# Pair stage of a four-layer graph network on one core: field products and one-hots merged, TensorE's and ScalarE's step written out by hand

## The chip, the core and the metric

The kernel runs on one NeuronCore of a Trainium2 chip. The metric is the device time of one execution in microseconds. Three executions of the kernel before took 3742.89, 3745.66 and 3747.49 us; the median, 3745.66 us, is the time before.

## What is computed

A graph has 6250 nodes with 64 features and 200000 edges, sorted by destination. Four graph layers follow each other, each with a residual sum and a layer norm. The change touches what the first layer does together with the building of the tables that all four layers use:

```python
msg  = x[src]
agg  = segment_sum(msg, dst, num_segments=N)          # N = 6250
deg  = segment_sum(ones, dst, num_segments=N)
mean = agg / maximum(deg, 1.0)[:, None]
sage(x) = mean @ Wn + bn + x @ Wr
h   = relu(sage1(x) + x @ Wl1 + bl1)
out = sage2(h) + h @ Wl2 + bl2
x   = layernorm(x + out)
```

The other layers (a normalised sum, a cosine-weighted sum and an attention with a softmax over each node's edges) come later in the program and are the same before and after.

## The kernel before, in words

The nodes are cut into NB = 49 blocks of P = 128. The pair stage (`pairs_sp`, `pairs_pool`, `pairs_act`, `pairs_pe`, `pairs_dve`) turns the edge list into dense tables: for each destination block it sorts its edges into slots, one column of slots per source block, makes one-hots of source row and destination row for each of the 49 pairs of blocks, and multiplies them on TensorE into a 128 x 128 matrix of edge counts. These counts are stored for later layers (`AD`), and at once multiplied with the features. The one-hots are stored too (`OND`, `OSD`).

The stage is a software pipeline of `LAST` = 53 steps. In step t five destination blocks are in work (`at_step`): j = t is ranked, jb = t - 1 is sorted into slots, e = t - 2 has its slots copied out, i = t - 3 is counted and aggregated, d = t - 4 goes through the dense layer. Each engine runs its own written program; the engines meet only in semaphores. A step has NG4 = 13 places n, and each engine's program says what it does at each place:

- VectorE (`pairs_dve`): `sources` (L734, L739: one-hots of the source block), `ranks` (L744: two reductions for each half), `rank_hots` (L753: one-hots of the rank, 128 x 2304), `fields` (L758: eight products for each half, one field each, 128 x 882), `slots` (L764, L767: copies out of PSUM), `hots` (L781: one-hots of the rows, for each of 7 groups of 7 pairs one instruction for the source, one for the destination, 128 x 896) and the dense layer's `dense` (L789 to L804).
- TensorE (`pairs_pe`): `offsets` (L597), `runs` (L612 to L615, two halves), `records` (L586), `slots` (L630, two halves of 54 matmuls), `count` (L642, 13 groups of up to four 128-column matmuls into one of two banks), `use` (L655, as many 193-column matmuls) and `dense` (L667 to L679).
- ScalarE (`pairs_act`): `records` (L508), the offsets' copy (L562, semaphore `off_ev`), the other half of the slots' copy (L559, `slot_ea`), `count`'s copy of a bank to SBUF (L546, `ev4`, with the store to `AD`), and `dense` (L515 to L536, the last with two DMA issues).
- SyncE stores the one-hots after `hot8`, two transfers for each group; a group's buffer (`NHB` = 3) is written again when both stores (`hot_st`) and the counts that read it are done. POOL fetches the records of block j.

Two waits matter below. `runs(j, 0)` waits for `off_ev`, and VectorE's sum of the layer's output (`dense`, L801, semaphore `x_in`) waits for `t_out`, the end of a chain TensorE - ScalarE - TensorE - ScalarE that begins with the transpose at L667. Both are in the written order of the engines: an engine that waits holds back everything that stands behind the wait.

The field products broadcast one number for each edge over 49 source blocks. The layout of a field record is (field, column, 2):

```python
def fields(j, h, f0, f1):
    for f in range(f0, f1):
        ins = dve.tensor_tensor(FR[h][:, :, f, :, :], OH[j % 2][:, HC * h:HC * h + HC, :, :],
                                bc(L_[j % NL][:, 2 + f, HC * h:HC * h + HC, :].unsqueeze(2), [P, HC, NB, 2]), ALU.mult)
```

Of the kernel before, what the change touches and what calls it, by code (L numbers as in the profile page):

```python
# [14 lines left out]
P = 128  # L15
# [38 lines left out]
def gnn_kernel(nc, x, src, dst, eattr, ew, ew2, W1n, b1n, W1r, Wl1, bl1, W2n, b2n, W2r, Wl2, bl2,  # L54
               W2g, b2g, dcoef, cpar, spar, W3, watt, bias3, out):
    with ExitStack() as ctx:
# [366 lines left out]
        L_ = [t.bitcast(BF16).rearrange("p (f c k) -> p f c k", f=NF, k=2) for t in (part(o2, 180), part(o2 + 180, 180), EDG[:, 9180:9360])]  # L423
        NL = len(L_)
# [16 lines left out]
        OS = [EDG[:, 4730 + 448 * i:4730 + 448 * i + 448].bitcast(BF16).rearrange("p (c r) -> p c r", r=P) for i in range(NHB)]  # L441
        OD = [EDG[:, 6074 + 448 * i:6074 + 448 * i + 448].bitcast(BF16).rearrange("p (c r) -> p c r", r=P) for i in range(NHB)]
# [3 lines left out]
        sdb = [EDG[:, 8958 + 98 * i:9056 + 98 * i].bitcast(BF16).rearrange("p (s j k) -> p s j k", s=2, k=2) for i in range(2)]  # L446
# [48 lines left out]
        def pairs_act(act):  # L495
# [56 lines left out]
            for t in range(LAST):  # L552
# [3 lines left out]
                for n in range(NG4):  # L556
                    if e is not None and n == 1:
                        act.wait_ge(slot_ev.at, e + 1)
                        slot_ea.by(act.activation(E3[:, e, 2:4, :].rearrange("p f j -> p (f j)"), ps[3][:, 2 * NB:4 * NB], ACT.Copy))  # L559
                    if j is not None and n == 0:  # L560
                        act.wait_ge(off_mm.at, j + 1)
                        off_ev.by(act.activation(offb, ps[2][0:CP, 256:256 + NB], ACT.Identity, bias=sc[0:CP, 40:41]))  # L562
                    if j is not None and j + 1 < NB and n == 8:
                        records(j + 1)
                    if i is not None and n >= 2:
                        count(i, n - 2)
                    if d is not None:
                        dense(d, n)
                if i is not None:
                    count(i, NG4 - 2)  # L570
                    count(i, NG4 - 1)
# [7 lines left out]
        def pairs_pe(pe):  # L579
# [103 lines left out]
            for t in range(LAST):  # L683
                j, jb, e, i, d = at_step(t)
                for n in range(NG4):
                    if j is not None:
                        if n == 0:
                            offsets(j)
                        elif n in (1, 5):
                            runs(j, (1, 5).index(n))  # L690
                        elif n == 7 and j + 1 < NB:
                            records(j + 1)
                    if jb is not None and n in (5, 10):
                        slots(jb, (5, 10).index(n))
                    if i is not None and n >= 2:
                        count(i, n - 2)
                    if i is not None and n >= 3:
                        use(i, n - 3)
                    if d is not None:
                        dense(d, n)  # L700
                if i is not None:
                    count(i, NG4 - 2)
                    use(i, NG4 - 3)
# [7 lines left out]
        def pairs_dve(dve):  # L711
# [94 lines left out]
            for t in range(LAST):  # L806
# [3 lines left out]
                for n in range(NG4):  # L810
# [18 lines left out]
                    if i is not None:  # L829
                        hots(i, n)  # L830
# [1585 lines left out]
```

## Time and profile before

| | |
|---|---|
| median of 3 executions | 3745.66 us (3742.89 to 3747.49) |
| the profiled execution | 3748.18 us, span 3746.4 us |
| TensorE busy | 2979.8 us, 80% of the span |
| VectorE busy | 2992.7 us, 80% |
| ScalarE busy | 2163.3 us, 58% |
| POOL busy | 1391.9 us, 37% |
| DMA | 907.48 MB, 242 GB/s over the span |

The profile is one execution on the chip. Its page gives the busy time of each engine, the same in 40 slices of 94 us, the chain of work that ended last, and the groups of instructions by source line; views of the trace give the same for any stretch, and the instructions in order of time. PE is TensorE, PEld its weight loads (one before each matmul, overlapping with it), DVE VectorE, ACT ScalarE, SP SyncE. In a row of the time view a run of equal instructions is one line with its count; a note in brackets says how long the engine stood idle before it and which instruction released it.

### The profile page before, as it was taken

Reading aid. Unit: us, or ns where it says so; the run is one execution under the profiler, and the core shown is the slowest. Engines: PE = TensorE matmul, PEld = TensorE weight load, DVE = VectorE, ACT = ScalarE, POOL = GpSimd, SP = SyncE. Lnnn points to the kernel's source line nnn. Section 1 sums busy time; section 2 is a strip of 40 time slices with the busy share of each in tenths; the row PEclk is TensorE's granted clock in tenths of the full one; section 3 lists DMA queues with packets and bytes.
Section 4 is the critical chain, followed back from the end, with each engine's and each line's share of the span. In section 5 each row is a group of like instructions: output and inputs, shape, how many; then the busy total and the mean of one; then the engine's idle time right before and its main releaser. Section 6 shows DMA issues by size and latency. Waiting matters only on the chain.

```text
span 3746.4 us, 123047 instructions
## 1 busy us (share of the span) xinstructions
PE 2979.8 (80%) x50473; PEld 2668.3 (71%) x50473; DVE 2992.7 (80%) x5785; ACT 2163.3 (58%) x5758; POOL 1391.9 (37%) x1155
## 2 busy tenths in 40 slices
PE   0198888888888869989878878777776877888886
PEld 0177777777777759989777777777765777787775
DVE  7599999999999953323488888888866999999996
ACT  6323333333333330000199988888975988899887
POOL 2000000000000000000079989898992555555554
PEclk9999999999999979999999999999986898888887
DMA  8146666666666679988688877877856888888884
GB/s 220 56 140 209 211 211 210 213 209 211 205 203 209 206 258 367 373 320 326 253 272 273 268 239 260 265 255 241 276 170 228 284 273 271 275 280 276 269 274 133
DMA packets 606673, 907.48 MB, mean 242 GB/s; under 512 B 358505, under 2 KB 494858, under 8 KB 587163
## 3 DMA queue, kind: packets, MB, share of 16 engines
q1 hardware_dynamic: 583992, 800.62, 65.3%
q10 hardware_dynamic: 19763, 94.38, 6.7%
q8 instruction: 406, 6.65, 0.7%
q0 software_dynamic: 2352, 4.52, 0.6%
q14 instruction: 160, 1.31, 0.1%
HBM read 651.96 MB, written 247.40 MB: 240 GB/s over the span
## 4 chain that ended last, share of the span: by engine, by line
DVE 31%; PE 28%; ACT 13%; issue 10%; POOL 6%; DMA 5%; ACTq 0%; DVEq 0%; SPq 0%; POOLq 0%
PE ps L976 8%; PE ps L630 7%; DVE U L758 5%; ACT U L1556 5%; DMA U<-AD 3%; DVE EDG L781 3%; POOL EDG L1197 3%; DVE EDG L1684 2%; POOL EDG L1189 2%; DVE U L1736 2%; ACT U L1258 2%; ACT U L546 2%; DVE A L1318 1%; PE ps L655 1%; PE ps L1218 1%
## 5 line engine op out<-in xcount | busy, mean ns | idle before, releaser
L546 ACT ACTIVATE U<-ps 128x512 bf16<-128x512 f32 (+1 forms) x637 | 359.3, 573 | 667.6 <-PE ps L642 667.3
L1189 POOL TENSOR_TENSOR EDG<-U,edge 128x512 f32<-128x512 f32 (+1 forms) x196 | 213.8, 1096 | 726.3 <-DVE edge L1341 688.7
L491 POOL DMA_INDIRECT U<-REC,nod x49 | 45.4, 926 | 1165.1 <-PE ps L586 1043.2
L1556 ACT ACTIVATE U<-U,T 128x65 f32<-128x65 f32 x1806 | 460.0, 341 | 30.9 <-PE ps L1647 25.2
L976 PE MATMUL ps<-U 128*128 128x192 bf16 x4802 | 418.2, 248 | 32.5 <-DMA U<-AD 32.2
L976 PEld LDWEIGHTS ps<-U 128*128 128x128 bf16 x4802 | 402.7, 99 | 41.4 <-DMA U<-AD 38.1
L781 DVE TENSOR_TENSOR EDG<-edge,EDG 128x896 bf16<-128x896 bf16 x686 | 406.5, 618 | 11.3 <-DMA OSD<-EDG 7.2
L1584 POOL TENSOR_TENSOR U<-U 128x455 f32<-128x455 f32 x258 | 284.6, 1105 | 229.6 <-DVE U L1736 229.6
L655 PE MATMUL ps<-EDG,U 128*128 128x193 bf16 x2401 | 313.0, 252 | 61.8 <-ACT U L546 40.6
L1225 PE MATMUL ps<-U 128*128 128x65 bf16 x7203 | 289.2, 195 | 72.6 <-DVE A L1318 72.0
L630 PE MATMUL ps<-U 128*128 128x98 bf16 (+1 forms) x5292 | 342.7, 224 | 0.3 <-DVE U L758 0.3
L630 PEld LDWEIGHTS ps<-U 128*128 128x128 bf16 x5292 | 329.0, 98 | 5.3 <-DVE U L758 0.5
L1199 POOL TENSOR_TENSOR EDG<-EDG 128x896 f32<-128x896 f32 (+1 forms) x172 | 313.3, 1821 | 13.5
L1197 POOL TENSOR_TENSOR EDG<-EDG 128x896 f32<-128x896 f32 (+1 forms) x172 | 307.6, 1789 | 13.3 <-ACT EDG L1277 13.3
L1225 PEld LDWEIGHTS ps<-U 128*128 128x128 bf16 x7203 | 254.1, 99 | 80.7 <-DVE A L1318 80.3
L1218 PE MATMUL ps<-U 128*128 128x65 bf16 x7203 | 291.3, 195 | 13.1 <-ACT U L1260 8.0
L758 DVE TENSOR_TENSOR U<-U 128x882 bf16<-128x882 bf16 x528 | 294.5, 609 | 0.0
L1318 DVE TENSOR_TENSOR A<-ps,U 128x455 f32<-128x455 f32 x343 | 210.4, 623 | 99.8 <-ACT U L1268 81.8
L1218 PEld LDWEIGHTS ps<-U 128*128 128x128 bf16 x7203 | 273.3, 99 | 17.9 <-issue 10.1
L1277 ACT ACTIVATE EDG<-U,edge 128x64 f32<-128x64 f32 x1029 | 279.4, 338 | 10.0 <-PE ps L1237 7.8
L655 PEld LDWEIGHTS ps<-EDG,U 128*128 128x128 bf16 x2401 | 181.5, 99 | 132.2 <-ACT U L546 119.9
L642 PE MATMUL ps<-EDG 128*128 128x128 bf16 x2401 | 245.6, 222 | 30.4 <-DVE EDG L781 30.2
(319 smaller groups left out, 6777.6 us busy)
## 6 DMA issues: line engine op xcount, KB each, us to landing
U<-ROWS SPq DMA_DIRECT2D x411, 448.0 KB, 4.7
U<-AD SPq DMA_DIRECT2D x98, 1568.0 KB, 8.6
OND<-EDG SPq DMA_DIRECT2D x343, 224.0 KB, 2.5
OSD<-EDG SPq DMA_DIRECT2D x343, 224.0 KB, 3.2
AD<-U ACTq DMA_DIRECT2D x49, 1568.0 KB, 6.5
EDG<-ROWS SPq DMA_DIRECT2D x171, 448.0 KB, 6.1
U<-OND SPq DMA_DIRECT2D x303, 224.0 KB, 5.0
U<-OSD SPq DMA_DIRECT2D x213, 224.0 KB, 4.8
```

What stands on the lines that cost most here:

```text
L546: ev4.by(act.activation(prow[i % NPW][:, P * g:P * (g + m)], ps[4 + gg % 2][:, 0:P * m], ACT.Copy))
L630: ins = pe.matmul(ps[3][:, o:o + NB * (f1 - f0)], w_, FR[h][:, c, f0:f1, :, k], start=(h + c + k + f0 == 0), stop=(last and f0 == 0))
L655: ins = pe.matmul(ps[6][:, 0:XW], prow[i % NPW][:, P * j:P * j + P], Xs[:, j, :], start=(j == 0), stop=(j == NB - 1))
L758: ins = dve.tensor_tensor(FR[h][:, :, f, :, :], OH[j % 2][:, HC * h:HC * h + HC, :, :], bc(L_[j % NL][:, 2 + f, HC * h:HC * h + HC, :].uns ...
L781: ins = dve.tensor_tensor(o_[r].rearrange("p c (r k) -> p c r k", k=2), bc(r1v.unsqueeze(1), [P, 7, D, 2]), bc(sdb[i % 2][:, s, 7 * b:7 * ...
L976: ins = pe.matmul(ps[q][:, 0:192], arow[r][:, P * j:P * j + P], (XsB if p else XsA)[:, j, :, :].rearrange("p s f -> p (s f)"), start=(j == ...
L1189: ins = pool.tensor_tensor(VD[:, v:v + w, 0, KA * D:G * D].rearrange("p w (k f) -> p w k f", f=D), W_, bc(c_.unsqueeze(3), [P, w, G - KA, ...
L1197: rem3.by(pool.tensor_tensor(VD[:, v:v + w, 1, :], VD[:, v:v + w, 0, :], VH[:, v:v + w, 0, :], ALU.subtract))
L1199: low3.by(pool.tensor_tensor(VD[:, v:v + w, 2, :], VD[:, v:v + w, 1, :], VH[:, v:v + w, 1, :], ALU.subtract))
L1218: ins = pe.matmul(ps[h][:, 65 * k:65 * k + 65], rw[r][:, 2 * P * k + P:2 * P * k + 2 * P], Ws[:, i0 + k, s_, 0:65], start=(s_ == 0), stop= ...
L1225: ins = pe.matmul(ps[2 + h][:, 65 * k:65 * k + 65], rw[r][:, 2 * P * k:2 * P * k + P], Ws[:, j, s_, 0:65], start=(s_ == 0), stop=(s_ == 2))
L1556: ins = act.activation(V4[k % NV][:, 0, c, :], H[k % NHR][:, c, :], ACT.Copy, scale=a4[d % 2][:, s:s + 1])
```

## The change

Only the pair stage changes, in three ways.

First, VectorE's instructions are merged. `fields` makes all eight field products of five, then of four columns in one instruction (128 x 3920 and 128 x 3136), where before one instruction made one field of nine columns. `hots` makes source and destination one-hots of a group in one instruction (128 x 1792). The buffers are laid out for it: the record tile becomes (column, field, 2) for its last eight fields, which ScalarE's `records` now writes with two copies; `sdb` becomes (group, source/destination, column), and `OS`, `OD` are two halves of one buffer. The places of `ranks`, `fields` and the dense steps within VectorE's step shift by one or two.

Second, TensorE's step is no longer a loop over n but a written list, and the two transposes of the slot rows (`dense` at L678) move from late in the step to its start, and wait for what the step before left.

Third, ScalarE's step is a written list too: `slot_ea` now stands before `off_ev`, and the copy of the transposed rows with its two DMA issues stands early, before `records`.

```diff
-        L_ = [t.bitcast(BF16).rearrange("p (f c k) -> p f c k", f=NF, k=2) for t in (part(o2, 180), part(o2 + 180, 180), EDG[:, 9180:9360])]
+        LT = [t.bitcast(BF16) for t in (part(o2, 180), part(o2 + 180, 180), EDG[:, 9180:9360])]
+        L_ = [l[:, 0:4 * CP].rearrange("p (f c k) -> p f c k", f=2, k=2) for l in LT]
+        LF = [l[:, 4 * CP:2 * NF * CP].rearrange("p (c f k) -> p c f k", f=8, k=2) for l in LT]
...
+        HOT = [EDG[:, 4730 + 896 * i:4730 + 896 * i + 896].bitcast(BF16).rearrange("p (s c r) -> p s c r", s=2, r=P) for i in range(NHB)]
+        OS, OD = ([h[:, s, :, :] for h in HOT] for s in range(2))
...
 ScalarE
-                rec_ev.by(act.activation(L_[j % NL].rearrange("p f c k -> p (f c k)"), psT[:, 0:360], ACT.Copy))
+                act.activation(LT[j % NL][:, 0:4 * CP], psT[:, 0:4 * CP], ACT.Copy)
+                rec_ev.by(act.activation(LF[j % NL].rearrange("p c f k -> p f c k"),
+                                         psT[:, 4 * CP:360].rearrange("p (f c k) -> p f c k", f=8, k=2), ACT.Copy))
...
+                if e is not None:
+                    act.wait_ge(slot_ev.at, e + 1)
+                    slot_ea.by(act.activation(E3[:, e, 2:4, :].rearrange("p f j -> p (f j)"), ps[3][:, 2 * NB:4 * NB], ACT.Copy))
+                if j is not None:
+                    act.wait_ge(off_mm.at, j + 1)
+                    off_ev.by(act.activation(offb, ps[2][0:CP, 256:256 + NB], ACT.Identity, bias=sc[0:CP, 40:41]))
                 if i is not None:
+                    count(i, 0)
+                if d is not None:
+                    dense(d, 11)
+                    dense(d, 3)
+                if j is not None and j + 1 < NB:
+                    records(j + 1)
+                if i is not None:
+                    for n in range(1, 5):
+                        count(i, n)
...
 TensorE
                 if n == 4:
                     pe.wait_ge(cat_d.at, i + 1)
                     pe.wait_ge(cat_x.at, i + 1)
-                    if i:
-                        pe.wait_ge(row_ev.at, i)
-                        pe.wait_ge(x_in.at, i)
+                    pe.wait_ge(row_ev.at, i + 1)
...
-                elif n == 10:
-                    pe.wait_ge(t_out.at, i + 1)
-                    pe.wait_ge(x_in.at, i + 1)
+                elif n == 2:
+                    if i:
+                        pe.wait_ge(x_in.at, i)
...
+                if j is not None:
+                    offsets(j)
                 if i is not None:
+                    count(i, 0)
+                if j is not None:
+                    runs(j, 0)
+                if d is not None:
+                    dense(d, 2)
+                if j is not None and j + 1 < NB:
+                    records(j + 1)
+                if i is not None:
+                    count(i, 1)
+                    count(i, 2)
+                    use(i, 0)
+                    use(i, 1)
+                if jb is not None:
+                    slots(jb, 0)
...
 VectorE
+            def fields(j, h, c0, c1):
+                n = c1 - c0
+                o_ = OH[j % 2][:, HC * h + c0:HC * h + c1, :, :].rearrange("p c i k -> p c (i k)")
+                l_ = LF[j % NL][:, HC * h + c0:HC * h + c1, :, :].rearrange("p c f k -> p (c f) k")
+                ins = dve.tensor_tensor(FR[h][:, c0:c1, :, :, :], bc(o_.unsqueeze(2), [P, n, 8, 2 * NB]),
+                                        bc(l_.unsqueeze(2), [P, 8 * n, NB, 2]), ALU.mult)
+                (fld_hot if c1 == HC else dv).by(ins)
...
+                hot8.by(dve.tensor_tensor(HOT[r].rearrange("p s c (r k) -> p (s c) r k", k=2), bc(r1v.unsqueeze(1), [P, 14, D, 2]),
+                                          bc(sdb[i % 2][:, b, :, :].rearrange("p s (c k) -> p (s c) k", k=2).unsqueeze(2), [P, 14, D, 2]),
+                                          ALU.is_equal))
```

How the order of the instructions changes, at three places.

VectorE, the first places of a full step, before: L753 `rank_hots`, L781 `hots`, L758 `fields` of one field each, L764 and L767 `slots`, L789 the start of the dense layer.

```order
L753 TENSOR_TENSOR U<-iota,EDG 128x2304
L781 TENSOR_TENSOR EDG<-edge,EDG 128x896 x2
L758 TENSOR_TENSOR U<-U 128x9x98 x3
L764 TENSOR_SCALAR E<-ps 128x98
L767 TENSOR_SCALAR EDG<-ps 128x196
L781 TENSOR_TENSOR EDG<-edge,EDG 128x896
L758 TENSOR_TENSOR U<-U 128x9x98 x3
L789 TENSOR_REDUCE A<-ps 128x64
```

And now (L792 `rank_hots`, L820 `hots`, L800 `fields`, L806 and L809 `slots`, L828 to L832 the dense layer's start):

```order
L792 TENSOR_TENSOR U<-iota,EDG 128x2304
L820 TENSOR_TENSOR EDG<-edge,EDG 128x1792
L800 TENSOR_TENSOR U<-U 128x3920
L806 TENSOR_SCALAR E<-ps 128x98
L809 TENSOR_SCALAR EDG<-ps 128x2x7x14
L820 TENSOR_TENSOR EDG<-edge,EDG 128x1792
L828 TENSOR_REDUCE A<-ps 128x64
L829 COPY deg<-ps 128x1
L830 TENSOR_SCALAR nod<-ps 128x1
L832 RECIPROCAL rdeg<-nod 128x1
L800 TENSOR_TENSOR U<-U 128x3136
```

Two `hots` of a group are one instruction, six products of this stretch are two, and the next group's `hots` comes before the second part of the products.

ScalarE, the end of a step and the start of the next, before: L533 to L536 copy and store the slot rows, L546 are `count`'s copies, L549 the store of the counts, L562 the offsets' copy, L559 the slots' copy, L515 a copy for the dense layer.

```order
L533 ACTIVATE EDG<-ps7 49x256
L535 DMA ROWS<-EDG 49x256
L536 DMA ROWS3<-EDG 49x2x128
L546 ACTIVATE U<-ps4 128x512
L546 ACTIVATE U<-ps5 128x512
L546 ACTIVATE U<-ps4 128x128
L549 DMA AD<-U 128x6272
L562 ACTIVATE EDG<-ps2,sc 18x49
L559 ACTIVATE E3<-ps3 128x98
L546 ACTIVATE U<-ps5 128x512
L546 ACTIVATE U<-ps4 128x512
L515 ACTIVATE MISC<-X 128x64
```

And now, from the store of the counts on: L562 is the slots' copy, L565 the offsets' copy, L550 `count`'s copies, L537 to L540 the slot rows, L519 the dense layer's copy, L510 and L511 `records`.

```order
L553 DMA AD<-U 128x6272
L562 ACTIVATE E3<-ps3 128x98
L565 ACTIVATE EDG<-ps2,sc 18x49
L550 ACTIVATE U<-ps5 128x512
L537 ACTIVATE EDG<-ps7 49x256
L539 DMA ROWS<-EDG 49x256
L540 DMA ROWS3<-EDG 49x2x128
L519 ACTIVATE MISC<-X 128x64
L510 ACTIVATE U<-ps2 128x72
L511 ACTIVATE U<-ps2 128x8x18x2
L550 ACTIVATE U<-ps4 128x512
L550 ACTIVATE U<-ps5 128x512
```

The slots' copy stands before the offsets' copy; the rows' copy with its two DMA issues and `records` stand between the first and the second of `count`'s copies.

TensorE, the start of a step, before: L597 `offsets`, L612 to L615 `runs`, L642 `count`, L655 `use`.

```order
L597 MATMUL ps2<-U,after18 18x49 x36
L612 MATMUL ps0<-U,triub 128x490
L613 MATMUL ps0<-U,onesb 128x245
L615 MATMUL ps0<-EDG,identb 128x98 x5
L612 MATMUL ps1<-U,triub 128x392
L613 MATMUL ps1<-U,onesb 128x196
L615 MATMUL ps1<-EDG,identb 128x98 x4
L642 MATMUL ps5<-EDG 128x128 x4
L642 MATMUL ps4<-EDG 128x128 x4
L655 MATMUL ps6<-EDG,U 128x193 x4
L642 MATMUL ps5<-EDG 128x128 x4
```

And now: L615 `offsets`, L660 `count`, L630 to L633 `runs`, L694 and L695 the transposes of the slot rows, L604 `records`.

```order
L615 MATMUL ps2<-U,after18 18x49 x36
L660 MATMUL ps5<-EDG 128x128 x4
L630 MATMUL ps0<-U,triub 128x490
L631 MATMUL ps0<-U,onesb 128x245
L633 MATMUL ps0<-EDG,identb 128x98 x5
L630 MATMUL ps1<-U,triub 128x392
L631 MATMUL ps1<-U,onesb 128x196
L633 MATMUL ps1<-EDG,identb 128x98 x4
L694 MATMUL ps7<-ident,E3 49x128
L695 MATMUL ps7<-ident,E3 49x128
L604 MATMUL ps2<-identb,U 128x36 x10
L660 MATMUL ps4<-EDG 128x128 x4
L660 MATMUL ps5<-EDG 128x128 x4
```

A `count` stands between `offsets` and `runs`, and the transposes and `records` follow `runs` directly.

## Rows read from the trace of the kernel before

**Rows 1.** The page: VectorE's busy tenths in 40 slices of 94 us

```profile
DVE  7599999999999953323488888888866999999996
```

**Rows 2.** Windows: us, PE, PEld, DVE, ACT, POOL busy (x), clock, DMA share, GB/s

```profile
500.00:700.00 200.00, 176.86 (x2371) 141.97 (x2367) 194.33 (x395) 72.12 (x174) 7.33 (x8) 1.00 0.67 213
```

**Rows 3.** Groups by form, 300 to 1200 us: count | busy us, mean ns | idle

```profile
L781 DVE TENSOR_TENSOR EDG<-edge,EDG 128x896 bf16<-128x896 bf16 x526 | 312.0, 617 | 0.0
...
L758 DVE TENSOR_TENSOR U<-U 128x882 bf16<-128x882 bf16 x408 | 227.8, 609 | 0.0
...
L753 DVE TENSOR_TENSOR U<-iota,EDG 128x2304 bf16<-128x2304 bf16 x75 | 101.3, 1351 | 0.0
...
L508 ACT ACTIVATE U<-ps 128x360 bf16<-128x360 bf16 x24 | 11.3, 472 | 0.0
```

**Rows 4.** VectorE in time: start, length, ..., xcount, [idle before <- releaser]

```profile
184.15 3.25 DVE L758 TENSOR_TENSOR U<-U 128x882 bf16<-128x882 bf16 x6
...
206.29 0.20 DVE L734 SCALAR_TENSOR_TENSOR EDG<-U 128x36 bf16<-128x36 bf16 x1 [1.35 <-ACT U L508]
...
611.96 0.22 DVE L801 TENSOR_TENSOR X<-X,ps 128x64 f32<-128x64 f32 x1 [0.64 <-ACT T L528]
...
614.38 0.19 DVE L734 SCALAR_TENSOR_TENSOR EDG<-EDG 128x36 bf16<-128x36 bf16 x1
...
619.69 0.35 DVE L767 TENSOR_SCALAR EDG<-ps 128x196 bf16<-128x196 f32 x1
...
638.34 0.20 DVE L734 SCALAR_TENSOR_TENSOR EDG<-U 128x36 bf16<-128x36 bf16 x1
...
1285.44 0.19 DVE L734 SCALAR_TENSOR_TENSOR EDG<-U 128x36 bf16<-128x36 bf16 x1
```

**Rows 5.** TensorE weight loads (one per matmul) in time, 607 to 623 us

```profile
607.98 0.30 PEld L670 LDWEIGHTS ps<-MISC 128*128 128x128 f32 x2
...
608.40 0.66 PEld L586 LDWEIGHTS ps<-identb,U 36*128 36x128 bf16 x10
...
609.09 0.23 PEld L642 LDWEIGHTS ps<-EDG 128*128 128x128 bf16 x4
...
611.56 3.33 PEld L630 LDWEIGHTS ps<-U 128*128 128x128 bf16 x54
...
614.84 0.30 PEld L642 LDWEIGHTS ps<-EDG 128*128 128x128 bf16 x4
...
615.10 0.32 PEld L655 LDWEIGHTS ps<-EDG,U 128*128 128x128 bf16 x4
...
615.41 0.13 PEld L678 LDWEIGHTS ps<-ident,E 128*49 128x49 f32 x1
...
615.61 0.32 PEld L642 LDWEIGHTS ps<-EDG 128*128 128x128 bf16 x4
...
619.50 0.98 PEld L597 LDWEIGHTS ps<-U,after 128*18 128x18 bf16 x36
...
620.99 0.10 PEld L612 LDWEIGHTS ps<-U,triub 128*128 128x128 bf16 x1 [0.51 <-ACT EDG L562]
...
622.53 0.23 PEld L642 LDWEIGHTS ps<-EDG 128*128 128x128 bf16 x4
```

**Rows 6.** ScalarE in time, 611 to 621 us

```profile
611.71 0.22 ACT L528 ACTIVATE T<-ps 128x64 f32<-128x64 f32 x1
...
616.64 0.36 ACT L533 ACTIVATE EDG<-ps 49x256 bf16<-49x256 f32 x1
...
617.72 1.08 ACT L546 ACTIVATE U<-ps 128x512 bf16<-128x512 f32 x2 [0.71 <-PE ps L642]
...
620.64 0.30 ACT L562 ACTIVATE EDG<-ps,sc 18x49 bf16<-18x49 f32 x1 [1.38 <-PE ps L597]
...
620.84 0.23 ACT L559 ACTIVATE E<-ps 128x98 f32<-128x98 f32 x1
```

**Rows 7.** The page: DMA issues, one line

```profile
OSD<-EDG SPq DMA_DIRECT2D x343, 224.0 KB, 3.2
```

More of the change, by code:

```diff
@@ L555, in pairs_act @@
                     node_terms()
[L556 to L568, printed above, removed]
-                if i is not None:
-                    count(i, NG4 - 2)
-                    count(i, NG4 - 1)
+                if e is not None:
[4 more added lines that the diff above has]
+                    off_ev.by(act.activation(offb, ps[2][0:CP, 256:256 + NB], ACT.Identity, bias=sc[0:CP, 40:41]))
+                if i is not None:
+                    count(i, 0)
[8 more added lines that the diff above has]
+                if d is not None:
+                    dense(d, 5)
+                if i is not None:
+                    count(i, 5)
+                    count(i, 6)
+                if d is not None:
+                    dense(d, 7)
+                if i is not None:
+                    count(i, 7)
+                if d is not None:
+                    dense(d, 9)
+                if i is not None:
+                    for n in range(8, NG4):
+                        count(i, n)
             for r in range(NPW):
@@ L684, in pairs_pe @@
                 j, jb, e, i, d = at_step(t)
[L685 to L700, printed above, removed]
@@ L701, in pairs_pe @@
-                if i is not None:
-                    count(i, NG4 - 2)
-                    use(i, NG4 - 3)
-                    count(i, NG4 - 1)
-                    use(i, NG4 - 2)
+                if j is not None:
+                    offsets(j)
+                if i is not None:
+                    count(i, 0)
+                if j is not None:
+                    runs(j, 0)
+                if d is not None:
+                    dense(d, 2)
+                if j is not None and j + 1 < NB:
+                    records(j + 1)
@@ new lines, in pairs_pe @@
+                if i is not None:
+                    count(i, 1)
[4 more added lines that the diff above has]
+                    slots(jb, 0)
+                if i is not None:
+                    count(i, 3)
+                    count(i, 4)
+                    use(i, 2)
+                    use(i, 3)
+                if d is not None:
+                    dense(d, 4)
+                if j is not None:
+                    runs(j, 1)
@@ new lines, in pairs_pe @@
+                if i is not None:
+                    count(i, 5)
+                    count(i, 6)
+                    use(i, 4)
+                    use(i, 5)
+                if d is not None:
+                    dense(d, 6)
+                if i is not None:
+                    count(i, 7)
+                    use(i, 6)
+                if d is not None:
+                    dense(d, 8)
+                if jb is not None:
+                    slots(jb, 1)
+                if i is not None:
+                    for n in range(8, NG4):
+                        count(i, n)
+                        use(i, n - 1)
@@ L754, in rank_hots @@
                                         bc(RK[:, j, HC * h:HC * h + HC, :].unsqueeze(2), [P, HC, P, 2]), ALU.is_equal))
-            def fields(j, h, f0, f1):
-                for f in range(f0, f1):
-                    ins = dve.tensor_tensor(FR[h][:, :, f, :, :], OH[j % 2][:, HC * h:HC * h + HC, :, :],
-                                            bc(L_[j % NL][:, 2 + f, HC * h:HC * h + HC, :].unsqueeze(2), [P, HC, NB, 2]), ALU.mult)
-                    (fld_hot if f == 7 else dv).by(ins)
+            def fields(j, h, c0, c1):
[5 more added lines that the diff above has]
+                (fld_hot if c1 == HC else dv).by(ins)
             def slots(e):
@@ L828, in pairs_dve @@
                         dense(d, n)
-                    if i is not None:
-                        hots(i, n)
+                    if i is not None and (n % 2 or n == 0):
+                        hots(i, (n + 1) // 2)
             own()
```

44 lines of the change are left out of this document (17 added, 27 removed).

## The prediction

> **What bounds the kernel now.** I read the page's slices first, to find the pair stage: VectorE stands at nine tenths from the third slice to the fourteenth and falls at the fifteenth [rows 1]. In a window in the middle of it VectorE is busy 194.33 of 200 us, TensorE 176.86, ScalarE 72.12, the granted clock is 1.00 (the level of 2.4 GHz) and the DMA engines stand at 0.67 [rows 2]. So VectorE ends the steps, with TensorE not far behind. A step begins with `sources` at L734: the fourth began at 206.29, the 49th at 1285.44, 45 steps of 23.98 us; one in between goes from 614.38 to 638.34 [rows 4]. In this step VectorE stands still once, 0.64 us before the sum at L801, for ScalarE's copy L528 at the end of the dense chain [rows 4]. That is 2.7% of the step, and the window's 5.67 idle of 200 us are 2.8% [rows 2]: no other wait is left. VectorE's own work is 23.98 - 0.64 = 23.34 us a step.
>
> **What merging takes from VectorE.** A step has 14 `hots` and 16 `fields` instructions; there will be 7 and 4, with the same elements. So 19 instructions go, and what goes with each is its fixed part. One 128 x 896 takes 617 ns, one 128 x 2304 takes 1351 [rows 3]: (1351 - 617) / 1408 = 0.521 ns for an element. Of the 609 ns of a 128 x 882 product [rows 3], 460 are elements and 149 fixed. But these lie partly over each other: six products in a row take 3.25 us [rows 4], (3.25 - 0.609) / 5 = 0.528 us from start to start, of which only 0.068 is fixed. I take the start-to-start price, since VectorE issues one behind the other here: 19 x 0.068 = 1.29 us a step. VectorE's floor is 23.34 - 1.29 = 22.05.
>
> Here a rule says something else. The Trainium skill, "VectorE: DVE Perf Modes", section "The DRAIN you can't avoid", says that the next instruction does not start until the pipeline has emptied. By that rule the whole 0.149 would go with each instruction, 2.83 us a step, and the floor would be 20.5. The six products speak against it: they overlap by 609 - 528 = 81 ns each.
>
> That the element rate stays is a choice. The new product reads its 98 one-hot elements eight times over and its record value 49 times in pairs. L753 has the same two kinds of repetition (256 elements of a table nine times, a pair 128 times) and runs at 0.521 ns [rows 3], so I take the same.
>
> **Other parts.** `slots` writes its 196 elements in another order: from its 0.35 [rows 4] I change nothing; a doubled element part, 0.2 us, would be the upper bound. `records` on ScalarE becomes two copies (72 and 288 elements for 360): one took 472 ns [rows 3], and the slots' copy of 98 takes 0.23 [rows 6], so the second copy adds between nothing and 0.23; I take 0.1, as ScalarE's copies overlap too: the offsets' copy starts at 620.64, takes 0.30, and the next starts at 620.84 [rows 6]. The stores of one-hots keep their number and size; each has 3.2 us to landing [rows 7], and a buffer is written again three groups later, about 7 us; both stores of a group waited for the second instruction before too, so nothing is gained or lost. Covered by this distance, they would cost VectorE a wait only if a landing doubled.
>
> **What the written order does.** Two engines' lists must fit into 22.05 us. TensorE's own work in a step, by starts of weight loads [rows 5]: two halves of slot matmuls at 614.84 - 611.56 = 3.28; two `runs` at 622.53 - 620.99 = 1.54; 12.25 groups of `count` (615.10 - 614.84 = 0.26 at most) and `use` (615.41 - 615.10 = 0.31), 7.0; `offsets` 1.0; `records` 609.09 - 608.40 = 0.69; the dense matmuls about 1.2, with 0.42 for L670 and 0.20 for the transposes. That is 19.5, so 2.5 us are left for its waits.
>
> The tightest thing is a loop through three engines. ScalarE now copies the slots before the offsets, so `off_ev`, and with it `runs(j, 0)`, cannot come before VectorE's `slots`. Before, VectorE ended `slots` at 619.69 + 0.35 = 620.04 and the offsets' copy came only at 620.64, when TensorE had finished `offsets` [rows 4, 6]: the pin is new, but was not far off. From it the lists run, engine after engine, to the sum at L801, whose wait holds VectorE, and VectorE then runs to the next `slots`:
>
> - VectorE, from L801 to the end of `slots`: before, 620.04 - 611.96 = 8.08 [rows 4]. One group's `hots` (1.07) now stands ahead of L801, two merges take 0.14, and the products in this stretch are one of 3920 elements (2.11) instead of three of 882 (1.58): 8.08 - 1.07 - 0.14 + 0.53 = 7.4.
> - The two copies on ScalarE and their handoffs: 0.6 [rows 6]. `runs`: 1.54. Transposes 0.20 and the time to their result 0.25.
> - The rows' copy and two DMA issues on ScalarE, 617.72 - 616.64 = 1.08 [rows 6]; behind them the dense copy and `records`, 0.6; the second of `count`'s copies, which all this holds back, 0.6 of the 1.08 of two [rows 6]. This is the wait that the change adds: the second `use` and, behind it, the first half of the slot matmuls stand there.
> - `use` and slot matmuls 0.31 + 3.28; two counts, two uses and a wait of about 0.35 for a copy, 1.5; L667 and `runs` 1.7; the same counts and uses again 1.5; two dense matmuls, a count and a use 1.4; the copy L528 with 0.22 [rows 6] and its handoffs 0.3.
>
> The other lines make 0.6 + 1.54 + 0.45 + 2.3 + 3.6 + 1.5 + 1.7 + 1.5 + 1.4 + 0.3 = 14.9, and the loop 22.3; with `count` at 0.22 us (4 x 128 columns at 2.4 GHz, my lower estimate) 22.1. VectorE's floor and the loop are level. I take 22.15.
>
> Before, the dense chain began only when `use` of the step was far along, and its two DMA issues stood between `count`'s last copies (the 0.71 us at 617.72 [rows 6]). That cost goes; what is late next is the same L801, by some tenths.
>
> **The sum.** 45 steps x (23.98 - 22.15) = 82 us. The incomplete steps at both ends and the 49th hold some 76 merged instructions, 5 us, of which I count 4, since those steps also wait for other things. The profiled execution took 3748.2, so it would take 3662; the median of the runs stands 2.5 below the profiled one: **3660 us**. The later stages are untouched.
>
> **Rivals.**
> - *The loop is longer than VectorE's floor* (TensorE's and ScalarE's lists become the bound). For it: the loop is level already, has some twenty handoffs that I priced at 0.05, and TensorE has 2.5 us for all its waits. If each handoff took 0.03 more, the step would be 22.75: gain 45 x 1.23 + 3 = 58, time 3688. Against it: its longest waits (the rows' copy with its issues, the copies of `count`) are priced from rows, and where `records` or a count is ready early the loop only gets shorter.
> - *The merged products lose the element rate* (the other side). If an instruction of three pattern levels took one more 0.521 ns for each element, 14112 product elements would add 7.35 us: a step of 29.4, 49 x 5.4 = 265 us more, time 4010. From 1.83 us / 14112 = 0.13 ns more for an element on, the kernel is slower. Against it stands L753 [rows 3]; for it, that no row has a factor with rows of 98.
> - *The step does not shorten* (the list does not do what it says: the new wait for `slots` on ScalarE and the held-back copy give back all): the loop would have to be 1.7 us longer than I make it. Time 3745.
>
> **How the numbers follow.** My forecast (a step of 21.9 to 22.4 us) gets 0.64, the longer loop 0.24, no change 0.05, the lost rate 0.07. About 0.2% (7.5 us) is what a measurement of this kernel can tell from no change. The first two make it faster: 0.88; the same 0.05; slower 0.07. The range: a step of 21.85 and 5 us at the ends give 3745.7 - 101 = 3644, rounded down to 3642; upwards it takes in most of the longer loop, a step of 22.9: 3745.7 - 45 x 1.08 - 3 = 3694. The rest of the longer loop, no change and the lost rate, together 0.17, are left out.
>
> **What would show it.** The steps should begin 22.15 us apart (`sources`, now L773); the 128 x 3920 product should take 3920 x 0.521 + 149 = 2.19 us and the 128 x 1792 one-hot 1.08. VectorE should wait, if at all, before its sum (now L840) for ScalarE's copy (now L532), by 0.1 to 0.4 us. TensorE should be busy over 0.93 of a step, wait before `runs` for the offsets' copy (now L565), and before the second `use` for `count`'s copy (now L550), by about a microsecond. I am wrong if a product takes over 4 us, if VectorE waits at another place (before `ranks` or `hots`), or if the steps are under 21.8 us.

## The result, and the profile after

The changed kernel takes **3709.57 us** (median of 4 runs, 3706.08 to 3718.32), beside 3744.27 for the kernel before (4 runs, 3740.96 to 3747.49): a ratio of 0.991, 95% interval 0.9899 to 0.9922. It is faster by 35 us. The forecast was 86 us, and 3709.57 lies outside the range of 3642 to 3694. The profiled execution of the changed kernel took 3718.32 us, its span is 3716.5.

The merging did what was forecast. VectorE's groups by form, 300 to 1200 us (count | busy us, mean ns | idle before):

```profile
L820 DVE TENSOR_TENSOR EDG<-edge,EDG 128x1792 bf16<-128x1792 bf16 x269 | 291.5, 1084 | 23.5 <-issue 17.3 <-PE ps L660 6.1
L800 DVE TENSOR_TENSOR U<-U 128x3920 bf16<-128x3920 bf16 x52 | 114.0, 2192 | 0.0
...
L800 DVE TENSOR_TENSOR U<-U 128x3136 bf16<-128x3136 bf16 x52 | 92.5, 1778 | 0.0
```

The forecast was 1.08 us for the one-hot and 2.19 for the product; the rows say 1084 and 2192 ns. The unmerged instructions of the kernel before are in [rows 3].

But the steps are not 22.15 us apart. From the fourth `sources` to the 49th (201.44 to 1257.79) 45 steps have a mean of 23.47 us, and they fall into two kinds: 14 take 22.5 to 22.6 us, 26 take 23.9 to 24.5, and five lie elsewhere between 22.1 and 23.0. One of the long kind, on VectorE in time (columns as in [rows 4]):

```profile
601.61 0.22 DVE L840 TENSOR_TENSOR X<-X,ps 128x64 f32<-128x64 f32 x1 [0.85 <-ACT T L532]
...
602.88 0.19 DVE L773 SCALAR_TENSOR_TENSOR EDG<-EDG 128x36 bf16<-128x36 bf16 x1
...
608.65 0.35 DVE L809 TENSOR_SCALAR EDG<-ps 128x196 bf16<-128x196 f32 x1
...
619.86 1.09 DVE L820 TENSOR_TENSOR EDG<-edge,EDG 128x1792 bf16<-128x1792 bf16 x1 [0.98 <-issue]
...
625.55 0.22 DVE L840 TENSOR_TENSOR X<-X,ps 128x64 f32<-128x64 f32 x1 [0.85 <-ACT T L532]
...
626.82 0.19 DVE L773 SCALAR_TENSOR_TENSOR EDG<-U 128x36 bf16<-128x36 bf16 x1
```

This step goes from 602.88 to 626.82, 23.94 us. VectorE waits 0.85 us before its sum, where the forecast had put its wait (0.1 to 0.4 us), and 0.98 us before a `hots`, for which this row names nothing; of 27 such waits six are put down to `count` (L660), which reads the buffer that `hots` writes again. Instruction by instruction, each of the 27 `hots` starts 0.09 us after the last matmul of that `count`, so `count` ends all of them. So the bound has moved from VectorE to the lists of TensorE and ScalarE. What they wait for is seen on ScalarE in time, the same step:

```profile
607.86 0.35 ACTq L553 DMA_DIRECT2D AD<-U  x1
...
611.57 0.38 ACT L537 ACTIVATE EDG<-ps 49x256 bf16<-49x256 f32 x1 [1.42 <-PE ps L695]
611.97 0.27 ACTq L539 DMA_DIRECT2D ROWS<-EDG  x1
612.28 0.86 ACTq L540 DMA_DIRECT2D ROWS<-EDG  x1
613.18 0.26 ACT L519 ACTIVATE MISC<-X 128x64 f32<-128x64 f32 x1 [1.24 <-issue]
...
613.75 1.08 ACT L550 ACTIVATE U<-ps 128x512 bf16<-128x512 f32 x2
```

The rows' copy and its two issues hold ScalarE from 611.57 to 613.18, 1.61 us, and the second copy of `count` begins at 613.75. TensorE's weight loads in time show who stands behind it:

```profile
609.56 0.10 PEld L630 LDWEIGHTS ps<-U,triub 128*128 128x128 bf16 x1 [0.22 <-ACT EDG L565]
...
614.40 0.45 PEld L673 LDWEIGHTS ps<-EDG,U 128*128 128x128 bf16 x4 [1.49 <-ACT U L550]
614.87 4.52 PEld L648 LDWEIGHTS ps<-U 128*128 128x128 bf16 x54
619.33 0.49 PEld L660 LDWEIGHTS ps<-EDG 128*128 128x128 bf16 x8
```

TensorE stands still for 1.49 us before the second `use`, and then the 54 slot matmuls take 4.46 us (614.87 to 619.33), where before they took 3.28 [rows 5]. The windows of this stretch say why (us, busy PE, PEld, DVE, ACT, POOL, granted clock, DMA share, GB/s):

```profile
610.00:614.00 4.00, 3.14 (x36) 2.14 (x35) 3.96 (x9) 1.34 (x6) 1.47 (x1) 1.00 0.97 374
614.00:617.00 3.00, 2.60 (x23) 2.46 (x24) 3.00 (x5) 0.83 (x2) 0.23 (x1) 0.50 0.92 242
617.00:618.00 1.00, 1.00 (x16) 0.98 (x14) 1.00 (x1) 0.00 (x0) 0.00 (x0) 0.78 0.59 173
618.00:620.00 2.00, 2.00 (x36) 2.00 (x34) 1.02 (x2) 0.20 (x1) 0.00 (x0) 1.00 0.66 175
```

The granted clock is 1.00 (2.4 GHz) up to 614 us, 0.50 (1.2 GHz) from 614 to 617, and 1.00 again from 618. It fell at 614.0 us, in the last 0.4 us of TensorE's standstill; in the 26 long steps it fell between 0.65 us before and 0.58 us after TensorE resumed. Over a longer stretch the mean is below one, where [rows 2] had 1.00:

```profile
500.00:700.00 200.00, 184.98 (x2468) 152.34 (x2466) 188.82 (x239) 79.19 (x187) 13.76 (x8) 0.97 0.69 211
```

In a step of the short kind the same standstill is there, and the clock holds:

```profile
544.91 0.29 PEld L673 LDWEIGHTS ps<-EDG,U 128*128 128x128 bf16 x4 [1.48 <-ACT U L550]
545.19 3.37 PEld L648 LDWEIGHTS ps<-U 128*128 128x128 bf16 x54
```

The kernel before stood still too: in 43 of its 45 steps a `use` waits 1.0 us or more for ScalarE's copy, and there the clock stayed at 1.00 [rows 2]. In the step of [rows 4]:

```profile
618.37 0.28 PEld L655 LDWEIGHTS ps<-EDG,U 128*128 128x128 bf16 x4 [1.00 <-ACT U L546]
```

So from the trace alone there are two losses: the longer standstill, and a clock at half speed behind it in some steps.

### The profile page after: what moved, and what is told of

Same layout as the page of the kernel before. It is cut to its first block, busy times and chain, and to the rows that moved or that the text cites. A ratio compares the mean times of both kernels' runs of the same rounds, so it can differ in the third digit from the quotient of the medians.

```text
span 3716.5 us, 122116 instructions
## 1 busy us (share of the span) xinstructions
PE 2983.3 (80%) x50473; PEld 2682.6 (72%) x50473; DVE 2931.3 (79%) x4854; ACT 2185.8 (59%) x5807; POOL 1425.5 (38%) x1155
## 4 chain that ended last, share of the span: by engine, by line
PE 35%; DVE 25%; ACT 16%; issue 9%; POOL 6%; DMA 6%; ACTq 2%; DVEq 0%; SPq 0%; POOLq 0%
PE ps L648 9%; PE ps L1013 7%; ACT U L1593 4%; DMA U<-AD 4%; PE ps L673 3%; ACT U L550 3%; POOL EDG L1234 3%; DVE U L800 3%; DVE EDG L1721 2%; DVE U L1773 2%; POOL EDG L1226 2%; ACT U L1295 2%; PE ps L660 2%; PE ps L633 2%; PE ps L630 2%
## 5 line engine op out<-in xcount | busy, mean ns | idle before, releaser
L550 ACT ACTIVATE U<-ps 128x512 bf16<-128x512 f32 (+1 forms) x637 | 345.5, 571 | 460.4 <-PE ps L660 454.1
L493 POOL DMA_INDIRECT U<-REC,nod x49 | 78.4, 1600 | 1096.6 <-PE ps L604 975.6
L1013 PEld LDWEIGHTS ps<-U 128*128 128x128 bf16 x4802 | 401.8, 98 | 41.4 <-DMA U<-AD 38.4
L820 DVE TENSOR_TENSOR EDG<-edge,EDG 128x1792 bf16<-128x1792 bf16 x343 | 371.6, 1084 | 46.3 <-issue 25.9
L648 PE MATMUL ps<-U 128*128 128x98 bf16 (+1 forms) x5292 | 373.2, 234 | 0.0
L648 PEld LDWEIGHTS ps<-U 128*128 128x128 bf16 x5292 | 361.8, 104 | 5.4
L1262 PEld LDWEIGHTS ps<-U 128*128 128x128 bf16 x7203 | 253.5, 99 | 80.8 <-DVE A L1355 80.6
L1255 PEld LDWEIGHTS ps<-U 128*128 128x128 bf16 x7203 | 273.5, 99 | 17.5 <-issue 9.7
L1105 DVE TENSOR_REDUCE A<-ps 128x64 f32<-128x192 f32 x98 | 34.3, 355 | 291.7 <-PE ps L1013 291.5
L800 DVE TENSOR_TENSOR U<-U 128x3920 bf16<-128x3920 bf16 (+1 forms) x132 | 261.8, 1985 | 0.0
```

Source lines behind the costliest of these rows:

```text
L550: ev4.by(act.activation(prow[i % NPW][:, P * g:P * (g + m)], ps[4 + gg % 2][:, 0:P * m], ACT.Copy))
L648: ins = pe.matmul(ps[3][:, o:o + NB * (f1 - f0)], w_, FR[h][:, c, f0:f1, :, k], start=(h + c + k + f0 == 0), stop=(last and f0 == 0))
L800: ins = dve.tensor_tensor(FR[h][:, c0:c1, :, :, :], bc(o_.unsqueeze(2), [P, n, 8, 2 * NB]), bc(l_.unsqueeze(2), [P, 8 * n, NB, 2]), ALU.mult)
L820: hot8.by(dve.tensor_tensor(HOT[r].rearrange("p s c (r k) -> p (s c) r k", k=2), bc(r1v.unsqueeze(1), [P, 14, D, 2]), bc(sdb[i % 2][:, b, ...
L1013: ins = pe.matmul(ps[q][:, 0:192], arow[r][:, P * j:P * j + P], (XsB if p else XsA)[:, j, :, :].rearrange("p s f -> p (s f)"), start=(j == ...
L1255: ins = pe.matmul(ps[h][:, 65 * k:65 * k + 65], rw[r][:, 2 * P * k + P:2 * P * k + 2 * P], Ws[:, i0 + k, s_, 0:65], start=(s_ == 0), stop= ...
```

## The experiments

My theory was that the place of the rows' copy and its issues on ScalarE costs both. The rivals were the new pin of the offsets' copy behind VectorE's `slots`, and a list that is too long by itself, whatever the clock does. Medians are in us; a ratio is to the kernel before, run beside it.

| run | time | ratio, 95% interval | steps (us) |
|---|---|---|---|
| the changed kernel | 3709.57 | 0.991 (0.9899 to 0.9922) | 22.6 and 24 |
| rows' issues behind the third copy | 3650.32 | 0.9741 (0.9724 to 0.9757) | 21.9, nine of 22.7 |
| standstill filled with matmuls | 3677.4 | 0.9814 (0.9798 to 0.9831) | 22.6, twelve up to 23.6 |
| offsets' copy first | 3710.09 | 0.9897 (0.988 to 0.9913) | 22.6 and 24 |
| merging only | 3707.7 | 0.9899 (0.9883 to 0.9916) | 23.1 |
| lists only | 3746.86 | 0.9995 (0.9985 to 1.0005) | 23.6 and 24.3 |
| both moves | 3642.92 | 0.9721 (0.9705 to 0.9737) | 21.9 |
| fetch of records held back | 3717.96 | 0.9918 (0.9901 to 0.9934) | 22.6 and 24 |
| store of counts later | 3654.41 | 0.9757 (0.974 to 0.9773) | 22.1 |

**The rows' issues behind the third copy of `count`.**

```diff
 ScalarE
                 if d is not None:
-                    dense(d, 11)
                     dense(d, 3)
...
                 if i is not None:
-                    for n in range(1, 5):
+                    for n in range(1, 3):
+                        count(i, n)
+                if d is not None:
+                    dense(d, 11)
+                if i is not None:
+                    for n in range(3, 5):
                         count(i, n)
```

> Edit: on ScalarE alone, the copy of the slot rows with its two DMA issues is moved from behind the first of count's copies to behind the third. Theory A (in the changed kernel these 1.6 us hold back the second of count's copies, so TensorE stands still 1.5 us before the second use; that alone makes a step 22.6 us, and in 27 of 45 steps a stretch at half clock follows the standstill and makes it 24.0): the standstill falls to about 0.4 us, the granted clock is 1.00 through the stage, all steps are about 22.1 us, the time is 45 x (23.47 - 22.1) = 62 us under the changed kernel's, about 3648. Rival B (the clock falls because TensorE has more to do in a shorter step): steps shorten by at most 0.5 us where the clock is whole, and the low stretches stay or grow more frequent, time 3690 or more. Rival C (the slots' copy before the offsets' copy holds the loop): no change, 3710.

It took 3650.32 us. The standstill before the second `use` (now L677) is 0.44 us and the slot matmuls are at full speed:

```profile
611.58 0.28 PEld L677 LDWEIGHTS ps<-EDG,U 128*128 128x128 bf16 x4 [0.44 <-ACT U L550]
611.85 3.37 PEld L652 LDWEIGHTS ps<-U 128*128 128x128 bf16 x54
```

36 of the 45 steps take 21.9 to 22.1 us; nine take 22.7. This one move of three instructions gives 59 us over the changed kernel, so the place of the rows' copy and issues is the cause of the loss. It takes away the standstill and most falls of the clock together; the next run parts them. In the nine longer steps the clock still falls, at another place: TensorE waits before `runs` for the offsets' copy, and soon after it works at half speed (weight loads in time, then two windows). Such a wait does not always bring a fall: 33 steps have one of about 0.6 us, and nine of these a fall.

```profile
629.74 0.10 PEld L634 LDWEIGHTS ps<-U,triub 128*128 128x128 bf16 x1 [0.62 <-ACT EDG L565]
...
634.06 4.27 PEld L652 LDWEIGHTS ps<-U 128*128 128x128 bf16 x54
```

```profile
631.00:632.00 1.00, 1.00 (x13) 0.72 (x13) 1.00 (x1) 0.00 (x0) 0.00 (x0) 1.00 0.96 401
...
634.00:636.00 2.00, 2.00 (x19) 1.88 (x18) 2.00 (x4) 0.20 (x1) 0.47 (x1) 0.50 0.89 241
```

**The standstill filled.** TensorE's list gets 22 matmuls ahead of the first `use`.

```diff
 TensorE
                     count(i, 2)
+                    if i:
+                        pe.wait_ge(summed.at, i)
+                    for _ in range(22):
+                        pe.matmul(ps[6][:, 2 * P:3 * P], triub[:, :], onesb[:, :], start=True, stop=True)
                     use(i, 0)
```

> Edit: the changed kernel with 22 matmuls of 128 columns into an unused part of a bank, just before the first use of a step, where TensorE would stand still 1.5 us; at 62 ns each they last 1.4 us. Nothing reads them. Theory A: the copies come no earlier, so a step with a whole clock stays at 22.6 us, but no stretch at half clock follows: all steps 22.6, time 45 x (23.47 - 22.6) = 39 us under the changed kernel's, about 3670. Rival B (load, not standstill, lowers the clock): more work on TensorE gives more low stretches, steps of 24.0 or longer, time 3710 to 3735.

It took 3677.4 us: a kernel with more work on TensorE is 32 us faster. In time, the added matmuls, the remaining standstill, and the slot matmuls:

```profile
602.16 1.27 PEld L717 LDWEIGHTS ps<-onesb,triub 128*128 128x128 bf16 x22
...
604.32 0.29 PEld L673 LDWEIGHTS ps<-EDG,U 128*128 128x128 bf16 x4 [0.61 <-ACT U L550]
604.59 3.37 PEld L648 LDWEIGHTS ps<-U 128*128 128x128 bf16 x54
```

The window row of the same 200 us as [rows 2]:

```profile
500.00:700.00 200.00, 194.12 (x2723) 161.37 (x2721) 193.47 (x248) 80.98 (x194) 15.60 (x9) 1.00 0.72 223
```

The clock is 1.00, and the steps of 24 us are gone: 33 of the 45 steps take 22.5 to 22.65 us, the others 22.7 to 23.6. In most steps the remaining standstill is 0.3 us. ScalarE's copy is as late as it was: the second `use` begins a median of 11.5 us after `sources` in both kernels. So 22.6 is what the late copy costs by itself, and the 1.4 us from 22.6 to 24.0 are the clock's.

**The offsets' copy first.** The slots' copy goes behind the offsets' copy again, which takes the new pin away.

```diff
 ScalarE
-                if e is not None:
-                    act.wait_ge(slot_ev.at, e + 1)
-                    slot_ea.by(...)
                 if j is not None:
                     act.wait_ge(off_mm.at, j + 1)
                     off_ev.by(...)
+                if e is not None:
+                    act.wait_ge(slot_ev.at, e + 1)
+                    slot_ea.by(...)
```

> Edit: on ScalarE alone, the offsets' copy is put back ahead of the slots' copy. Rival C (this order pins runs behind VectorE's slots and makes the loop too long): runs starts about 0.2 to 0.6 us earlier in each step, steps shorten by as much, time 3685 to 3700. Theory A: TensorE ends offsets only about 0.1 us before the slots' copy can start, so runs starts at most 0.25 us earlier, and what is gained there is lost again behind the rows' copy and the DMA issues: time 3700 to 3712, with the steps still of two lengths.

It took 3710.09 us, as the changed kernel. The rival of the pin falls: with the standstill in place the pin decides nothing.

**Each half alone.** Merging only: VectorE's code and `records` of the changed kernel, TensorE's and ScalarE's lists of the kernel before.

> Edit: the changed kernel's VectorE and its two-part records, with TensorE's and ScalarE's lists as they were before. It tells what the merging is worth alone. VectorE's own work is 22.05 us a step. If merging alone gave its full 1.3 us and the old wait of 0.64, a step would be 22.7 and the time 3687. Theory A has no stretch at half clock here, as the rows' copy stands where it stood; but the old lists were laid out for the old places of VectorE's instructions, and TensorE's count of a group would come late for the buffer that hots writes next: a wait of about 1 us on VectorE before hots, a step of 23.2, time 3710. If the time is under 3700, the written lists are what costs.

It took 3707.7 us, as much as the whole change. 44 of the 45 steps are 23.1 to 23.2 us and the clock is 1.00, but VectorE waits in each step before a `hots` (L785) for `count` (its waits, 300 to 1200 us: total, times, longest):

```profile
DVE EDG L785 <- PE ps L646: 24.1, 24, 1.0
DVE EDG L785 <- issue: 15.0, 15, 1.0
```

Lists only: the kernel before with the changed lists of TensorE and ScalarE.

> Edit: the kernel before, with its unmerged VectorE and one-part records, and the changed kernel's written lists on TensorE and ScalarE. It tells what the lists are worth alone. VectorE's own work is 23.34 us a step. Theory A: the rows' copy and its issues still hold the second use for 1.3 to 1.5 us, so a stretch at half clock follows in part of the steps: steps of 23.4 to 23.6 where the clock is whole, up to 25 where it is not, time 3725 to 3765, and granted clock under 1.00. Rival (the lists are sound and only the merging costs the clock): 1.00 throughout, all steps 23.4, time 3718.

It took 3746.86 us, no change that can be told. Here too the clock falls: TensorE waits 0.88 us before the second `use`, and the slot matmuls behind it take 4.68 us.

```profile
623.57 0.39 PEld L669 LDWEIGHTS ps<-EDG,U 128*128 128x128 bf16 x4 [0.88 <-ACT U L546]
624.05 4.68 PEld L644 LDWEIGHTS ps<-U 128*128 128x128 bf16 x54
```

So in the changed kernel the whole measured gain is what merging alone gives; the new lists take away its wait of 1.0 us before `hots` and put another in its place.

**Both moves**: the rows' issues behind the third copy, and the offsets' copy first (the first and the third edit together).

> Edit: the changed kernel with the rows' copy and its issues behind the third of count's copies, and also the offsets' copy ahead of the slots' copy. With the rows late, steps were 21.94 us but for nine of 22.7 with low clock, and TensorE stood still 0.6 us before runs, for the slots' copy to go first. If that standstill is what still lowers the clock, all steps become 21.94, clock 1.00, time about 6 us under that of the rows late, 3644. If the nine steps have another cause, no difference, 3650.

It took 3642.92 us, the fastest of all, 105 us below the kernel before. VectorE is busy all the time, and the clock is 1.00:

```profile
500.00:700.00 200.00, 192.22 (x2592) 154.13 (x2590) 199.38 (x255) 82.78 (x201) 17.95 (x9) 1.00 0.73 227
```

Its steps are 21.93 us, VectorE's floor (44 of 45 between 21.93 and 21.95). So the pin does cost something once the standstill is gone: with the offsets' copy first, TensorE's wait before `runs` is 0.22 us in place of 0.62, and the nine steps of 22.7 us with their falls of the clock are gone. The other rival falls with it: but for these two moves the lists are those of the changed kernel, and they fit into VectorE's 21.93 us.

**Why the second issue takes 0.86 us.** Two runs ask what it waits behind. In the first, POOL's fetch of records, which ran in the same microseconds (1.70 us from 612.53), is held back.

```diff
 POOL
                 if j >= 2:
                     pool.wait_ge(rec_t.at, j - 1)
+                if j >= 3:
+                    pool.wait_ge(rank_ok.at, 2 * (j - 2))
```

> Edit: the changed kernel, with POOL's fetch of the next records held until the second half of ranks, so that it does not run beside ScalarE's second DMA issue, which takes 0.86 us in the changed kernel and took 0.34 before. If the two disturb each other, the issue takes 0.34 again, the standstill before the second use falls from 1.5 to 1.0 us, a step with whole clock from 22.6 to 22.1, and the time to between 3650 and 3690. If the issue is long because the DMA queues are full of the counts' store of the step before (DMA share 0.95 to 1.2 just then), nothing changes: 0.86 and 3710.

The fetch now runs at another time (from 601.17 us, the issue from 612.88) and went from 1.72 to 0.98 us, but the rows' second issue stayed at 0.87 and the time at 3717.96 us. POOL is not what it waits for. In the second, ScalarE issues the store of the counts later: in the next step's list behind the third copy, and so behind the rows' two issues.

```diff
 ScalarE, count
-                if n == NG4 - 1:
-                    act.wait_ge(ev4.at, gg + 1)
-                    ad_st[i % NPW].by(act.dma_start(AD[i], prow[i % NPW]), 16)
+            def store(i):
+                act.wait_ge(ev4.at, (i + 1) * NG4)
+                ad_st[i % NPW].by(act.dma_start(AD[i], prow[i % NPW]), 16)
...
 ScalarE, the step
-                    for n in range(1, 5):
+                    for n in range(1, 3):
+                        count(i, n)
+                if d is not None:
+                    store(d)
+                if i is not None:
+                    for n in range(3, 5):
                         count(i, n)
```

> The changed kernel with one edit: ScalarE issues the store of the counts (AD) not at the end of a step's list but in the next step, behind the third copy of count; the rows' copy and its two issues stay where the change put them. It asks why the second of the rows' issues takes 0.86 us in the changed kernel and 0.34 in the kernel with the rows late, and what a shorter standstill of TensorE does. Theory A: the issue is slow because the 1568 KB of the store, issued 4.4 us before, are still on their way. Then the issue takes 0.34 again, ScalarE's copy of the second count comes 0.5 us earlier, and TensorE's standstill before the second use falls from 1.49 to about 0.97 us, which is what the forecast had assumed. What the granted clock does then is not known: if it falls all the same, the steps stay mixed (22.6 and about 24) and the time is 3695 to 3710; if it holds, the steps are 22.1 to 22.6 and the time is 3655 to 3675, and the only thing wrong with the forecast was the half microsecond. Theory B: the issue is slow at this place for another reason (the other queues' transfers): it takes 0.86 still, the standstill stays 1.4 to 1.5, and the time is 3705 to 3715.

The second issue over the whole run (min/median/max in ns), in the changed kernel:

```profile
L540 ACTq DMA_DIRECT2D ROWS<-EDG x49: 565/863/1458, 233.4 to 1338.9; - x49
```

and in this one:

```profile
L540 ACTq DMA_DIRECT2D ROWS<-EDG x49: 323/334/593, 236.1 to 1280.4; - x49
```

With it the standstill falls to 0.98 us, and the slot matmuls run at full speed:

```profile
614.89 0.28 PEld L679 LDWEIGHTS ps<-EDG,U 128*128 128x128 bf16 x4 [0.98 <-ACT U L550]
615.16 3.37 PEld L654 LDWEIGHTS ps<-U 128*128 128x128 bf16 x54
```

```profile
500.00:700.00 200.00, 188.34 (x2574) 153.66 (x2574) 198.64 (x258) 83.77 (x199) 15.54 (x9) 1.00 0.72 225
```

The time is 3654.41 us, with steps of 22.08 us (37 of 45 between 22.06 and 22.09). The rows' copy stands where the change put it, and all of the forecast is there: a standstill of about one microsecond, a step of 22.1, and a time 6 us below the forecast one. Theory A's numbers hold, and for the changed kernel the store ahead of the rows is shown to make the issue slow.

Lists only points the same way: there the second issue began 4.83 us behind the store's, and it ended 5.31 us behind it (622.37 - 617.06); in the changed kernel it ended 5.28 us behind it (613.14 - 607.86).

```profile
617.06 0.37 ACTq L549 DMA_DIRECT2D AD<-U  x1
...
621.89 0.48 ACTq L536 DMA_DIRECT2D ROWS<-EDG  x1
```

But the store is not the only thing that makes this issue slow. With both moves, where it comes about 6.5 us behind the store, it took longest of all, also in steps where the store's packets had ended a microsecond before it (5.48 us behind the store's issue, and the rows' second issue at 6.48):

```profile
L540 ACTq DMA_DIRECT2D ROWS<-EDG x49: 335/950/1463, 233.3 to 1266.1; - x49
```

It costs nothing there, since VectorE is busy all the time; what it waits for in that kernel no run shows.

## Why the prediction was wrong

By its own steps:

- **Merging, the element rate, the floor: right.** Products and one-hots took what was forecast. VectorE's floor is 21.93 us, read where nothing holds it (both moves), for 22.05. Of the old 23.34 that is 1.41 us for 19 instructions, 0.074 each beside the 0.068 of the working; the rule of the full drain would have given 2.83. The Trainium skill, "VectorE: DVE Perf Modes", section "The DRAIN you can't avoid", goes on that a next instruction that is not held back starts earlier. The forecast left this out; the overlap of 81 ns agrees with it. No rival of a lost rate is left.
- **`records`, the stores of one-hots: right, they cost nothing.** Between the fourth and the 49th `sources` the changed kernel's VectorE waits before its sum (33.4 us, 44 times) and before a `hots` (30.3 us, 27 times: in the 26 long steps and the first); all 27 end with `count`, none with a store.
- **The loop's terms on VectorE and at `runs`: right.** From the sum to the end of `slots` 609.00 - 601.61 = 7.39 us, for 7.4; from there to `runs` 609.56 - 609.00 = 0.56, for 0.6.
- **The rows' copy and its two issues: here the prediction failed.** The term was 1.08 us, taken from 617.72 - 616.64 in [rows 6]. It measured 613.18 - 611.57 = 1.61. In the row that I took the price from, the store of the counts was issued *after* the rows (in the kernel before the second issue has a median of 339 ns). The change leaves the store at the end of ScalarE's step and moves the rows to the start of the next, 4.1 us behind it (607.86 to 611.97). I counted what stands behind the issues on ScalarE, not what was issued ahead of them. Moving the store alone brings the term back to 1.09 (612.58 to 613.67).
- **What that half microsecond set off was not in the sum at all.** The sum priced the slot matmuls at 3.28 us, from a step with the clock at 1.00, and named the wait ahead of them ("This is the wait that the change adds") without asking what the clock does behind it. In 26 of the 45 steps their weight loads lie over 4.4 to 4.9 us, in place of 3.3 [rows 5].

The two make up the gap to what the list can do with the store out of the way. Against the run with the store later, whose step is 22.08: 45 steps x 0.5 us for the later copy are 23, 26 steps x 1.4 us for the clock 36, together 59 us. The 45 steps of the two profiled executions differ by 1056.4 - 996.4 = 60.0. Their spans differ by 3716.5 - 3649.9 = 66.6; the rest lies outside these steps, and I did not trace it. Run by itself, the filled standstill shows the first part: 3677.4 - 3654.4 = 23.

Of the rivals, the longer loop was right in kind (the lists of TensorE and ScalarE are the bound, and VectorE waits before its sum); it had 0.24, and the range left out its longest part. But its mechanism, some twenty handoffs dearer by 0.03 each, was not what happened: with the store moved the same handoffs fit into 22.08 us. The unchanged time and the lost element rate did not occur.

The section on what would show the steps said that TensorE would wait before the second `use` "by about a microsecond". 1.49 us in the step shown was the sign. One of its signs of being wrong came true as well: in the long steps VectorE waits before a `hots`.

## What to carry to other kernels

The price of a DMA issue depends on what was issued ahead of it: take it from a row with the same transfers ahead of it, or bound it from both sides. Where a change adds a standstill of TensorE, look at the granted clock of the stretch behind it, window by window, and price the work there at both levels; a mean over 200 us (0.97 here) hides a half clock of 3 us in some of its steps. And two halves of a change must be judged together: merging alone gave 38 us, the lists alone nothing, and both, with one store moved, 93.

## What the runs showed of the hardware

- Around the end of a standstill of about 1.5 us TensorE's clock fell to one half for some 3 us in 26 of 45 steps, though TensorE was busy 92% of the time (184.98 of 200 us). One standstill's length does not tell it alone. In the same execution 1.49 us had a fall, and 1.48 us and even 1.94 us (ending at 1059.61) had none. At 1.00 us (the kernel before) the clock held; at 0.98 us (store later) it fell in one step; at 0.9 to 1.5 us (lists only) it fell in 15; with the rows later it fell in nine, after no wait over 0.62 us. The first of the 45 steps, where the pipeline still fills, is left out of these counts. What else decides is open. The Trainium skill, "TensorE: Matmul & The Clock Gate", section "A second HAM failure mode: psum-queue depth-cycling", tells of a kernel whose TensorE pauses briefly between groups of matmuls and swings between the two clock levels; this trace agrees, with 22.6 and 24.0 us as the two prices of a step.
- The second DMA issue of the rows on ScalarE took a median of 0.86 us with a store of 1568 KB issued 4.4 us before it, and 0.33 with that store behind it. So the store's place decides in this kernel; whether by the queue's own order or by the load on the DMA engines (a share of 0.97 from 610 to 614 us) is not shown. Nor does the distance to the store give the price: at 4.8 us (lists only) the median was 0.49, at about 6.5 us (both moves) 0.95, at 6.9 us (rows later) 0.35. The Trainium skill, "DMA: Bandwidth & Descriptors", section "Queues, rings and completion order", says that on each of the 16 DMA engines the descriptors of ScalarE's row of rings are consumed in ring order, though a later one may finish its write first; that would start the rows behind the store. No run here has the store on another queue.
- Work that nothing reads made a kernel faster: 22 more matmuls in each step took off 32 us, by keeping the clock.
